# Attention with relative positions on one core: another order of the query blocks

## The chip, the cores and the metric

One core of one Trainium2 chip runs the whole program. Time is device time of one execution in microseconds; the kernel before is given as the median of its runs, and one more execution was profiled. Lower is better.

## The reference

A post-layer-norm transformer layer on x of shape 16 x 1024 x 256, in float32: attention with 16 heads of 16 features, causal, with relative position tables for keys and values, then a gated feed-forward layer whose weights are integers.

```
Q, K, V = (x @ W.T, split in 16 heads of 16)          # for Wq, Wk, Wv
idx     = clip(k - q, -256, 256) + 256                # relative distance
scores  = (Q K^T + einsum('qd,qkd->qk', Q, pek[idx])) / 4
attn    = softmax(where(k <= q, scores, -inf))
out     = attn V + einsum('qk,qkd->qd', attn, pev[idx])
x       = layernorm(x + out @ Wo.T)
x       = layernorm(x + (silu(x Wg^T) * (x Wu^T)) Wd^T)   # weights / 127
```

All distances below -256 share one row of each table. So only a band of 256 keys beside the diagonal needs a bias of its own, and the same band of probabilities a relative value.

## The kernel before, in words

Three functions run one after the other, each with its own program for every engine: `project` makes Q, K (in bf16 parts) and V and writes them to DRAM scratch; `attention` (line 268) reads them and writes the unnormalised output and its sums; `feed_forward` does the rest. Only `attention` is touched.

**Tiles.** `attention` works through 512 tiles: 16 batches, 4 groups of 4 heads each, 8 query blocks of 128 queries. A tile is one query block of the four heads of a group. Query block b needs its b+1 key blocks, so tiles differ in size: block 0 has one key block a head, block 7 has eight. `ORDER` (line 353) fixes the order of the blocks of a group; `q_block(k)` (line 355) reads the block of tile k from it. Buffers go by the position k, not by the block: the transposed probabilities `a_p_t` have a buffer for eight key blocks at even k and for four at odd k (line 320), and the far probabilities `a_far` one for five and one for one (line 315). So the blocks 7, 6, 5, 4 stand at even positions and 3, 2, 1, 0 at odd ones.

**What a tile needs.** TensorE multiplies Q by the relative key table (`biases`, line 692); ScalarE copies the result to `a_b_out` and SP writes it to `bias_scr` in DRAM (line 582). SP reads it back with rows shifted against each other (line 593), which turns distances into keys. GpSimd masks it (`mask`, line 653). TensorE makes the scores (line 688), VectorE adds the bias and takes the maximum (`maximum`, line 822: over the far blocks on line 834, over the last three on line 840), ScalarE takes the exponentials (lines 791 and 795). GpSimd puts the band of the probabilities together (`widen`, line 636), SP writes it to `prob_scr` (line 575) and reads it back shifted the other way as `a_band` (line 570). TensorE transposes the probabilities (line 755) and the band (line 762); VectorE and ScalarE copy the transposes to SBUF (`read_out`, line 499: VectorE on lines 511 and 517, ScalarE on line 798). TensorE multiplies them by V (`values`, line 703) and by the relative value table (`relative`, line 721). ScalarE copies the output to `a_o_t` (line 803) and SP stores it (line 612).

**What is done when.** Every engine runs the same steps k = 0, 1, 2, ... of four sub-steps u (one for each head), and a step mixes parts of several tiles. In step k are made: the scores, maximum and exponentials of tile k (TensorE and VectorE one head ahead); the biases of tile k+3, in sub-steps 0 and 2 (line 346); the transposes of tile k-1, a head in each sub-step; the band transposes of tile k-2 in sub-step 3 and of tile k-3 in sub-step 0 (line 347); two thirds of the values of tile k-2 in sub-steps 2 and 3, the last third of tile k-3 in sub-step 0 (line 348); the relative values and the output of tile k-3. Scores have two PSUM buffers (`a_s_ps`), used by the heads in turn. TensorE's work is in one fixed order, so it waits at line 759 with all that follows until the band has been read back.

**SP's queue.** In step k SP issues, in this order and each after its wait: the band read of tile k-2 (after its probabilities have landed, line 567), the write of the probabilities of tile k-1 (after `widen`), the bias write of tile k+3 (after ScalarE's second bias copy, sub-step 2), the bias read of tile k+2, one of the loads of the next group (q and k in the first four of eight steps, v in the fifth, lines 594 to 604), the store of tile k-3. A bias write moves 128 rows of `n` float32 values, `n` = 1024, or 512 for block 0 (`run_of`, line 396); the bias read 1152 or 512 a row, the write of the probabilities `n` + 128, the band read `n`. q and k loads are 384 KB in each of four steps, a v load 512 KB, a store 64 KB.

**The scratch.** `bias_scr` and `prob_scr` have four slots, tile k uses slot k % 4. The shifted reads also touch the pads between rows of `bias_scr`; before the first tile SP fills them with zeros (lines 550 to 554).

Of the kernel before, what the change touches and what calls it, by code (L numbers as in the profile page):

```python
# [12 lines left out]
P = 128  # L13
# [14 lines left out]
ROW = GRP * MAXD  # L28
WIDE = ROW + P
# [238 lines left out]
def attention(nc, qk_scr, v_scr, pek, pev, attn):  # L268
# [22 lines left out]
    with ExitStack() as ctx:  # L291
# [4 lines left out]
        bias_scr = nc.dram_tensor("bias_scr", (4, P + P * WIDE), F32).ap()  # L296
# [19 lines left out]
        prob = sb("a_prob", [P, 4, PROB_W])  # L316
        wide0 = sb("a_wide0", [P, P + GRP * P])
# [11 lines left out]
        pad_saved = sem("a_pad_saved")  # L329
# [20 lines left out]
        LOADS = ((0, 0),), ((1, 0),), ((0, 1), (0, 2)), ((1, 1), (1, 2))  # L350


        ORDER = (7, 3, 6, 2, 5, 1, 4, 0)

        def q_block(k):
            return ORDER[k % QB]

# [169 lines left out]
        def _(sp):  # L527
# [21 lines left out]
            sp.wait_ge(set_ready, SET)  # L549
            for slot in range(4):  # L550
                sp.dma_start(bias_scr[slot:slot + 1, 0:P], wide0[0:1, 0:P]).then_inc(pad_saved, 16)
                pads = bias_scr[slot, P:P + P * WIDE].rearrange("(q c) -> q c", c=WIDE)[:, ROW:WIDE]
                sp.dma_start(pads, wide0[:, 0:P]).then_inc(pad_saved, 16)
            sp.wait_ge(pad_saved, 16 * 8)

            def body(r, first, last):
# [608 lines left out]
def build(nc, x, wq, wk, wv, wo, pek, pev, wg, wu, wd, out):  # L1165
    nb, seq, dim = x.shape
    qk_scr = nc.dram_tensor("qk_scr", (2, nb * 2, 2, 3, P // 2, seq), BF16).ap()
    v_scr = nc.dram_tensor("v_scr", (nb * 4, seq, GRP * 2 * HD), F32).ap()
    attn = nc.dram_tensor("attn_scr", (nb * 2, 2, P, seq), F32).ap()
    project(nc, x, wq, wk, wv, pek, pev, qk_scr, v_scr)  # L1170
    attention(nc, qk_scr, v_scr, pek, pev, attn)
    feed_forward(nc, x, attn, wo, wg, wu, wd, out)
# [22 lines left out]
```

## Time and profile before

| | us |
|---|---|
| median of 3 runs | 5945.27 (5935.37 to 5958.6) |
| the profiled execution, its own time | 5937.08 |
| its span, first to last instruction | 5935.4 |
| attention, first to last maximum (line 840) | 452.3 to 4705.0 |
| TensorE busy over the span | 5156.7 (87%) |
| VectorE, ScalarE, GpSimd busy | 3809.4 (64%), 3447.7 (58%), 1838.5 (31%) |

Times in the rows are microseconds from the span's start unless marked ns. PE is TensorE's matmul, PEld its weight load, DVE is VectorE, ACT ScalarE, POOL GpSimd, SPq SyncE, which issues the DMAs. L762 is line 762 of the kernel. In a group of instructions x2048 is their number; what follows a bar is idle time of the engine just before them and what ended it. PEclk is TensorE's granted clock as a share of 2.4 GHz, the DMA share the mean busy share of the core's 16 DMA engines (it can read a little over 1). Busy times of TensorE hold the pipeline's own latency.

### The profile page before, as it was taken

The page shows a single profiled execution, that of the slowest core. Times are in us where ns is not written, and L with a number is a line of the kernel's source. Part 1 is how long each engine was busy: PE and PEld are TensorE (multiplying, and loading weights), DVE is VectorE, ACT ScalarE, POOL GpSimd, SP SyncE. Part 2 cuts the span into 40 slices and gives each one's busy share as a digit, 9 for nine tenths or more (in the row PEclk, how much of TensorE's full clock was granted, in tenths as well). Part 3 has the DMA queues.
Part 4 walks back from the last instruction along what each step waited for, and adds up shares of the span by engine and source line. Part 5 has one row for each costly group of instructions (what it writes and reads, how often), then busy time and mean ns, then how long its engine had stood idle before and what let it go on. Part 6 is the DMA issues. An engine that isn't in the chain of part 4 may idle for free. (4 is left out here: it accounts for less than half of the span.)

```text
span 5935.4 us, 143051 instructions
## 1 busy us (share of the span) xinstructions
PE 5156.7 (87%) x49460; PEld 3407.6 (57%) x49460; DVE 3809.4 (64%) x8777; ACT 3447.7 (58%) x7512; POOL 1838.5 (31%) x2516
## 2 busy tenths in 40 slices
PE   9977888888888888888888888888888799999999
PEld 5545555555555555555555555555555556666655
DVE  5546676676667766676667666776677645555554
ACT  4436777777777777777777777777677511111111
POOL 4443333333333333333333333333333211111111
PEclk9989999999999999999999999999999999999999
DMA  7888999999999999899999999899999711111111
GB/s 225 253 225 278 287 299 292 285 294 297 287 290 294 302 292 298 286 292 295 294 290 294 290 293 291 289 296 296 283 293 291 248 54 57 57 57 57 57 57 39
DMA packets 653784, 1417.28 MB, mean 239 GB/s; under 512 B 64004, under 2 KB 362088, under 8 KB 640872
## 3 DMA queue, kind: packets, MB, share of 16 engines
q1 hardware_dynamic: 653160, 1409.10, 75.7%
q8 instruction: 375, 6.14, 0.4%
q14 instruction: 249, 2.04, 0.1%
HBM read 737.46 MB, written 671.35 MB: 237 GB/s over the span
## 5 line engine op out<-in xcount | busy, mean ns | idle before, releaser
L791 ACT ACTIVATE a_prob<-a_neg_s,a_neg_max 128x384 f32<-128x384 f32 (+1 forms) x1792 | 1076.1, 601 | 275.1 <-DVE a_neg_max L840 255.8
L511 DVE COPY a_p_t<-a_t_ps 128x512 f32<-128x512 f32 (+3 forms) x1536 | 954.3, 621 | 258.5 <-PE a_t_ps L755 251.9
L688 PE MATMUL a_s_ps<-a_k,a_q 96*128 96x512 bf16 (+3 forms) x3072 | 860.1, 334 | 192.8 <-ACT a_far L795 178.2
L762 PE MATMUL a_t_ps<-a_ident,a_band 128*128 128x128 f32 x3840 | 630.6, 285 | 384.3 <-DMA a_band<-prob_scr 359.4
L798 ACT ACTIVATE a_b_out<-a_t_ps 128x512 f32<-128x512 f32 (+1 forms) x1024 | 582.2, 569 | 635.9 <-PE a_t_ps L698 632.7
L840 DVE CUSTOM_DVE_ANT_1 a_neg_s<-a_s_ps,a_bias,a_far_neg 128x384 f32<-128x384 f32 x1280 | 791.1, 618 | 237.3 <-DVE a_far_neg L834 237.3
L755 PE MATMUL a_t_ps<-a_ident,a_prob 128*128 128x128 f32 x5120 | 865.4, 276 | 0.2 <-DVE a_p_t L511 0.2
L834 DVE TENSOR_REDUCE a_far_neg<-a_s_ps 128x1 f32<-128x640 f32 (+4 forms) x1280 | 708.9, 554 | 220.5 <-PE a_s_ps L688 120.9
L716 PE MATMUL a_o_ps<-a_p_t,a_v 128*32 128x128 f32 x18432 | 832.1, 294 | 0.2 <-ACT a_o_t L803 0.2
L798 ACT ACTIVATE a_p_t<-a_t_ps 128x512 f32<-128x512 f32 (+3 forms) x1536 | 669.7, 436 | 155.2 <-PE a_t_ps L755 151.4
L795 ACT ACTIVATE a_far<-a_s_ps,a_neg_max 128x640 f32<-128x640 f32 (+4 forms) x1280 | 732.4, 572 | 0.0
L762 PEld LDWEIGHTS a_t_ps<-a_ident,a_band 128*128 128x128 f32 x3840 | 428.4, 144 | 519.9 <-issue 325.5
L659 POOL TENSOR_SCALAR_AFFINE_SELECT a_bias<-a_bias 128x512 f32<-128x512 f32 x384 | 243.6, 634 | 1439.5 <-DMA a_bias<-bias_scr 1402.5
L755 PE MATMUL a_t_ps<-a_ident,a_far 128*128 128x128 f32 x3840 | 653.7, 280 | 0.7 <-DVE a_p_t L511 0.5
L755 PEld LDWEIGHTS a_t_ps<-a_ident,a_prob 128*128 128x128 f32 x5120 | 612.8, 143 | 19.4 <-DVE a_p_t L511 0.4
L716 PEld LDWEIGHTS a_o_ps<-a_p_t,a_v 128*32 128x32 f32 x18432 | 452.3, 114 | 279.6 <-issue 264.8
L650 POOL TENSOR_TENSOR a_prob<-a_older,a_prob 128x640 f32<-128x640 f32 x384 | 593.2, 1545 | 32.0
L688 PEld LDWEIGHTS a_s_ps<-a_k,a_q 96*128 96x128 bf16 x3072 | 243.5, 97 | 519.9 <-ACT a_far L795 363.8
L1092 ACT ACTIVATE f_gate<-f_g_ps 128x512 f32<-128x512 f32 x192 | 114.7, 597 | 731.9 <-PE f_u_ps L1041 731.9
L517 DVE COPY a_band_t<-a_t_ps 128x512 f32<-128x512 f32 (+1 forms) x512 | 334.4, 653 | 285.6 <-PE a_t_ps L762 284.8
L755 PEld LDWEIGHTS a_t_ps<-a_ident,a_far 128*128 128x128 f32 x3840 | 460.6, 144 | 97.2 <-ACT a_b_out L798 46.5
L647 POOL TENSOR_SCALAR_AFFINE_SELECT a_older<-a_prob 128x512 f32<-128x512 f32 x384 | 243.6, 634 | 745.2 <-ACT a_far L795 616.4
(99 smaller groups left out, 6660.9 us busy)
## 6 DMA issues: line engine op xcount, KB each, us to landing
a_bias<-bias_scr SPq DMA_DIRECT2D x448, 576.0 KB, 6.2
prob_scr<-a_prob SPq DMA_DIRECT2D x448, 576.0 KB, 7.1
bias_scr<-a_b_out SPq DMA_DIRECT2D x448, 512.0 KB, 4.0
a_band<-prob_scr SPq DMA_DIRECT2D x448, 512.0 KB, 6.1
qk_scr<-p_parts SPq DMA_DIRECT2D x256, 192.0 KB, 3.4
v_scr<-p_v_out SPq DMA_DIRECT2D x256, 128.0 KB, 2.2
a_v<-v_scr SPq DMA_DIRECT2D x64, 512.0 KB, 7.0
attn_scr<-a_o_t SPq DMA_DIRECT2D x512, 64.0 KB, 6.4
```

Of the source, the lines that this page charges most:

```text
L511: copy(p_t[par][:, u, blocks[0] * P:(blocks[-1] + 1) * P], bank[:, 0:len(blocks) * P]) \
L517: copy(band_t[:, par, 2 * i:2 * i + 2, j:], by_head).then_inc(r_evac[i], 1)
L650: pool.tensor_tensor(slots(p, X_RAW, GRP + 1), (older if qb >= 2 else none)[:, :, :], slots(p, X_OWN - MAXD, GRP + 1), ALU.add).then_inc(w ...
L688: mm = pe.matmul(s_ps[:, u % 2, c:e], q_s[0:ROWS, g, u, qb * P:(qb + 1) * P], k_s[0:ROWS, g, u, c:e], start=True, stop=True)
L716: mm = pe.matmul(o_ps[h * VW:(h + 1) * VW, 0:P], v_s[:, g, j, h], p_t[par][:, h, j * P:(j + 1) * P], start=(j == 0), stop=False)
L755: mm = pe.transpose(bank[:, n * P:(n + 1) * P], prob_block(kk, u, b), ident[:, :])
L762: mm = pe.transpose(bank[:, n * P:(n + 1) * P], band_block(kk, 2 * i + n // 2, n % 2), ident[:, :])
L791: e = act.activation(near_prob(k, u, near(qb)), neg_s[:, u % 2, 0:w].rearrange("p (b c) -> p b c", c=P), ACT.Exp, bias=neg_max[:, u:u + 1] ...
L795: e = act.activation(far[par][:, u, 0:lo], s_ps[:, u % 2, 0:lo], ACT.Exp, bias=neg_max[:, u:u + 1])
L798: read_out(act, lambda o, i: act.activation(o, i, ACT.Copy), "act", r, k, u, first, last)
L834: dve.tensor_reduce(far_neg[:, u:u + 1], s_ps[:, u % 2, 0:lo], AX.X, ALU.max, negate=True).then_inc(far_max, 1)
L840: dve.tensor_tensor_reduce(by_block(neg_s[:, u % 2, 0:w]), by_block(s_ps[:, u % 2, lo:lo + w]), near_bias(par, u, near(qb)), -1.0, begin, ...
```

## The change

The order of the query blocks is another. Even positions keep 7, 6, 5, 4; the small blocks 3, 2, 1, 0 at the odd positions now come in rising order. The key blocks a head of the pairs (0, 1), (2, 3), (4, 5), (6, 7) were 12, 10, 8 and 6; they are 9 in each.

Block 0 stands at position 1 instead of 7, so its tiles use slot 1 of the scratch instead of slot 3. They are the first to use it, with shorter rows than the others. Therefore slot 1 is filled with zeros over whole rows (1152 values), and the source of the zeros is the first buffer of `a_prob`, which GpSimd has zeroed, instead of `a_wide`.

```diff
-        ORDER = (7, 3, 6, 2, 5, 1, 4, 0)
+        ORDER = (7, 0, 6, 1, 5, 2, 4, 3)
...
             for slot in range(4):
                 sp.dma_start(bias_scr[slot:slot + 1, 0:P], wide0[0:1, 0:P]).then_inc(pad_saved, 16)
-                pads = bias_scr[slot, P:P + P * WIDE].rearrange("(q c) -> q c", c=WIDE)[:, ROW:WIDE]
-                sp.dma_start(pads, wide0[:, 0:P]).then_inc(pad_saved, 16)
+                pads = bias_scr[slot, P:P + P * WIDE].rearrange("(q c) -> q c", c=WIDE)[:, 0 if slot == 1 else ROW:WIDE]
+                sp.dma_start(pads, prob[:, 0, 0:WIDE if slot == 1 else P]).then_inc(pad_saved, 16)
             sp.wait_ge(pad_saved, 16 * 8)
```

## Rows read from the trace of the kernel before

**Rows 1.** The page of the profiled execution, its first line.

```profile
span 5935.4 us, 143051 instructions
```

**Rows 2.** Busy time by stretch: the attention stage; the first line names the columns.

```profile
core 0: us, PE busy (x) PEld busy (x) DVE busy (x) ACT busy (x) POOL busy (x), PEclk, DMA share, GB/s
...
452.00:4705.00 4253.00, 3607.43 (x44138) 2466.61 (x44139) 2952.74 (x7417) 3095.41 (x6895) 1483.33 (x1726) 0.97 0.92 291
```

**Rows 3.** Busy time by stretch: one round of eight tiles, cut by tile.

```profile
3313.40:3321.70 8.30, 6.31 (x69) 3.47 (x68) 7.20 (x18) 6.22 (x14) 1.22 (x2) 1.00 0.85 290
3321.70:3329.30 7.60, 7.40 (x92) 5.45 (x93) 6.07 (x18) 6.87 (x17) 3.40 (x4) 1.00 0.96 269
3329.30:3338.70 9.40, 6.65 (x71) 4.31 (x69) 7.16 (x18) 8.54 (x18) 3.61 (x5) 1.00 1.01 308
3338.70:3349.30 10.60, 9.30 (x113) 6.80 (x114) 4.90 (x13) 5.25 (x11) 3.13 (x4) 0.84 0.88 274
3349.30:3356.70 7.40, 6.90 (x94) 4.61 (x92) 6.54 (x16) 5.87 (x14) 2.82 (x3) 1.00 1.01 267
3356.70:3365.60 8.90, 7.12 (x101) 5.26 (x102) 4.47 (x13) 5.64 (x14) 3.40 (x4) 1.00 1.01 367
3365.60:3372.30 6.70, 6.27 (x81) 3.98 (x79) 5.82 (x17) 5.45 (x14) 2.18 (x2) 1.00 0.83 236
3372.30:3379.90 7.60, 6.20 (x83) 4.54 (x83) 3.83 (x13) 4.63 (x14) 3.40 (x4) 1.00 0.98 344
```

**Rows 4.** Waits over the whole span: us in total, times, longest.

```profile
PE a_t_ps L762 <- DMA a_band<-prob_scr: 359.4, 288, 3.3
```

**Rows 5.** TensorE's instructions in order of time: start, duration, idle before in brackets.

```profile
3314.63 0.63 PE L762 MATMUL a_t_ps<-a_ident,a_band 128*128 128x128 f32 x4 [0.74 <-DMA a_band<-prob_scr]
...
3340.00 0.63 PE L762 MATMUL a_t_ps<-a_ident,a_band 128*128 128x128 f32 x4 [2.77 <-DMA a_band<-prob_scr]
3340.56 1.43 PE L716 MATMUL a_o_ps<-a_p_t,a_v 128*32 128x128 f32 x24
...
3358.44 0.63 PE L762 MATMUL a_t_ps<-a_ident,a_band 128*128 128x128 f32 x4 [1.74 <-DMA a_band<-prob_scr]
...
3359.78 0.86 PE L716 MATMUL a_o_ps<-a_p_t,a_v 128*32 128x128 f32 x24
3360.58 0.39 PE L698 MATMUL a_t_ps<-a_pk,a_q 96*128 96x256 bf16 x2
...
3373.43 0.63 PE L762 MATMUL a_t_ps<-a_ident,a_band 128*128 128x128 f32 x4 [1.13 <-DMA a_band<-prob_scr]
```

**Rows 6.** SP's transfers in order of time: start and duration of the issue.

```profile
3325.43 0.32 SPq L575 DMA_DIRECT2D prob_scr<-a_prob  x1
...
3331.82 0.37 SPq L570 DMA_DIRECT2D a_band<-prob_scr  x1
...
3348.53 0.32 SPq L582 DMA_DIRECT2D bias_scr<-a_b_out  x1
```

**Rows 7.** Groups by line and shape, 900 to 4600 us: count, busy us, mean ns.

```profile
L798 ACT ACTIVATE a_p_t<-a_t_ps 128x512 f32<-128x512 f32 x334 | 202.0, 605 | 16.2 <-PE a_t_ps L755 16.0
L798 ACT ACTIVATE a_p_t<-a_t_ps 128x128 f32<-128x128 f32 x336 | 91.5, 272 | 22.9 <-PE a_t_ps L755 22.8
L511 DVE COPY a_p_t<-a_t_ps 128x512 f32<-128x512 f32 x1000 | 688.6, 689 | 222.6 <-PE a_t_ps L755 216.8
L511 DVE COPY a_p_t<-a_t_ps 128x128 f32<-128x128 f32 x112 | 32.1, 286 | 0.0
L688 PE MATMUL a_s_ps<-a_k,a_q 96*128 96x384 bf16 x443 | 150.6, 340 | 11.2 <-ACT a_far L795 11.2
L688 PE MATMUL a_s_ps<-a_k,a_q 96*128 96x256 bf16 x441 | 123.2, 279 | 4.7
```

**Rows 8.** DMA issues: number, KB each, median us to landing.

```profile
prob_scr<-a_wide SPq DMA_DIRECT2D x64, 320.0 KB, 5.6
```

## The prediction

> **What bounds the kernel now.** I split the span first, because only the attention stage is touched: from 452 to 4705 us, 4253 us [rows 1, 2]. It makes 512 tiles, 64 rounds of the eight query blocks, so a round takes 66.5 us and 1 us a round is 64 us of the time. In this stretch no compute engine is full (TensorE 3607 us busy, ScalarE 3095, VectorE 2953), while the 16 DMA engines are busy 0.92 of it [rows 2]. The transfers are the nearest thing to a ceiling, and 0.08 of 4253 us, 340 us or 5.3 us a round, is all that any order could win from them.
>
> Then I cut one typical round at the start of each tile's maximum on VectorE. I call the pieces slots 0 to 7; they belong to blocks 7, 3, 6, 2, 5, 1, 4, 0 [rows 3]. Two kinds alternate. In the big slots (0, 2, 4, 6) VectorE and ScalarE work through the scores and TensorE has room (6.31 us of 8.30 in slot 0). In the small slots (1, 3, 5, 7) TensorE is nearly full (7.40 of 7.60 us, 9.30 of 10.60). That is because a tile's transposes run one step after its scores: every small slot carries the transposes of the big block before it. A pair of tiles is therefore no unit of work; a step mixes parts of four tiles.
>
> Slots 1 to 5 run with the DMA engines at 0.96, 1.01, 0.88, 1.01 and 1.01; slots 6, 7, 0 at 0.83, 0.98 and 0.85 [rows 3]. So there is a **loaded stretch**, in which the q, k and v loads of the next group are also moved, and a light one.
>
> The waits show how transfers become time: TensorE stands before its band transposes (line 762) until the band has come back, 288 times, 359.4 us in all, 5.6 us a round [rows 4]. In the round shown these are 0.74 us in slot 0, 2.77 in slot 3, 1.74 in slot 5 and 1.13 in slot 7 [rows 5]. The granted clock shows a second cost: after the wait of 2.77 us slot 3 has a mean of 0.84, part of it at 1.2 instead of 2.4 GHz, and 24 matmul records take 1.43 us where they take 0.86 elsewhere [rows 3, 5].
>
> The wait of slot 3 belongs to block 7. Its probabilities go out at 3325.43 us, the band is read back from 3331.82 on [rows 6], and TensorE goes on at 3340.00 [rows 5]. SP issues all of the stage's transfers, one after the other, and I take it that they are served about in that order. Ahead of that read then stand: the band of the tile before, these probabilities, the bias write and read of the next step, and a load. Whatever makes one of them longer makes this wait longer.
>
> **The change, part by part.** The same instructions run, with the same shapes and the same sums over a round; only their neighbours differ. The new slots belong to 7, 0, 6, 1, 5, 2, 4, 3.
>
> *Big slots.* In slot 0 the transposes of block 3 are now copied out in place of those of block 0: two ScalarE copies of 605 instead of 272 ns (0.67 us more) and two VectorE copies of 689 instead of 286 ns (0.81 us more) [rows 7]. Slot 2 is the mirror. Slot 6 takes three blocks for two and slot 4 two for three, a third of that. Both engines have idle time there (7.20 and 6.22 busy of 8.30 us [rows 3]), but each copy stands between two links of the chain score, maximum, exponential. Bounds 0 and 0.81; I take half: +0.4, -0.4, -0.2, +0.2 us for slots 0, 2, 4, 6.
>
> *Small slots*, where TensorE's own work counts. A block of scores is worth 340 - 279 = 61 ns a head [rows 7], and three of a tile's four heads lie in its slot: 0.18 us a block. A block of values is 8 records; 24 take 0.80 us from start to next start, so 0.27 us. Four band transposes take 0.56 us, so the half band of block 0 saves 0.28 us [rows 5].
> - Slot 1, block 0 for block 3: three blocks of scores less (-0.5), two blocks of values of the tile before more (+0.5), a whole band for half (+0.3): +0.3.
> - Slot 3, block 1 for 2: one block of scores less (-0.2), two of values less (-0.5), half a band (-0.3): -1.0.
> - Slot 5, block 2 for 1: +0.2 - 0.3 = -0.1.
> - Slot 7, block 3 for 0: +0.5 and one block of values +0.3: +0.8.
>
> The bounds are these numbers and zero, where TensorE happens to wait anyway. In the light stretch they count; in slot 3 the wait may swallow the saving.
>
> *Transfers.* Block 0 moves less: its bias write, probability write (320 KB [rows 8], 576 for the others) and band read are 256 KB smaller, its bias read 320 KB. The stage moves 291 GB/s at a share of 0.92, so 316 GB/s when busy [rows 2]: 0.83 us for 256 KB and 1.04 us for 320. The Trainium skill (DMA: Bandwidth & Descriptors, Anatomy of one DMA) lets data move at 436 GB/s above a fixed cost, which would make 256 KB worth 0.60 us, and the waits below a quarter shorter; the row decides here, since it has every shape of this kernel in it.
>
> Where the savings lie is what changes. Before, the small band stands just ahead of block 7's own way out and back (slot 1), the small bias write in step 4 and the small bias read in step 5, just ahead of the bands for which slots 6 and 7 wait. After, the small bias write and read fall into steps 6 and 7, where the DMA engines have room (0.83), and the small probabilities and band into steps 2 and 3, behind block 7's band. So:
> - Slot 2 waits for block 3's band, now whole and 0.83 later, of which about 0.4 isn't covered: with -0.4 from above, 0.
> - Slot 3: block 7's band comes 0.83 later, and slot 1 is 0.3 longer: wait +0.5, work -1.0, sum -0.5.
> - Slots 4 and 5: the bias write that precedes block 6's band is issued at 3348.53, at the very end of slot 3 [rows 6], so it moves with the slot; -0.2 shorter in slot 4 comes back as wait in slot 5. Sum -0.1.
> - Slot 6: a whole bias write ahead of its band, 0.83 less what is hidden: +0.3, with +0.2 from above +0.5.
> - Slot 7: a whole bias read ahead, 1.04, less slot 6's 0.5 and some cover: +0.3, with +0.8 of work +1.1.
> - Slot 0: the smaller bias write ahead takes away most of its 0.74: -0.5, with +0.4 from above -0.1.
> - Slot 1: +0.3.
>
> Sum: 0 - 0.5 - 0.1 + 0.5 + 1.1 - 0.1 + 0.3 = +1.2 us a round, 64 rounds: +77 us.
>
> *Once only.* The zeros for slot 1 of the bias scratch are 128 rows of 1152 values in place of 128, 524 KB more: 1.7 us at 316 GB/s, and SP waits for them before its first transfer. The last tile is block 3 instead of block 0, with its longer way out: by the two differences of 0.83 us and the four longer score rounds, some 4 us. Together +6 us. The other pads have another source tile and the same size: nothing.
>
> The profiled execution took 5937 us (span 5935.4), 8 us below the median of the runs. 5937 + 77 + 6 = 6020, and 8 more on the scale of the median: I say **6025 us**, 1.3% slower. Ends of this case: with all half-covered terms at zero and slot 7's work half hidden some +0.4 us a round, 5975; with slot 0's 0.8 and every transfer term in full some +2.4, 6105.
>
> **The rivals.**
> - *Levelling wins (faster).* Blocks 7 and 3 together are the heaviest pair, and behind them the DMA engines stand idle: 0.15 of 8.30 us in slot 0 and 0.12 of 10.60 in slot 3, 2.5 us a round [rows 3]. If slots 0 and 1 get shorter as the pair gets lighter, the next bias transfers are issued sooner, the queue stays full and the wait of slot 3 shrinks. It decides when slot 1 gets shorter than its 7.60 us. Half of the 2.5 us is 80 us: 5870; all of it 5790. The Trainium skill (Perfetto Trace Analysis, Optimization Strategy) says the same in general: where the most-contended engine changes over time, interleaving the regimes can help. By that rule this change wins. Against it: TensorE fills slot 1 to 7.40 of 7.60 us with block 7's transposes, which stay there, and slot 0 gets no shorter. Chance 0.25.
> - *Nothing comes of it.* Slot 7 has 1.13 us of wait and its additional work may run where that was; savings and delays then cancel to under 0.4 us a round: 5930 to 5970. For it: most terms come in pairs of opposite sign. Chance 0.2.
> - *Slower*, as forecast: the load of the transfers moves from the light stretch into the loaded one and the work the other way. Chance 0.55.
>
> **How the numbers follow.** About 0.5%, 30 us, is what a measurement of this kernel can tell from no change. The three cases give faster 0.25, same 0.2, slower 0.55. The range from 5880 to 6105 takes in the likeliest case's ends (5975 to 6105 by itself), the middle case and the nearer part of the fast one; about 0.15 lies below and 0.05 above.
>
> **What would show it.** Right: cut the same way, a round of the changed kernel is near 67.7 us; slot 7 grows by about 1 us and slot 6 by half of one, slot 3 keeps a wait of 3 us or more with a granted clock below 1, the DMA share of the stage falls from 0.92 to about 0.90. Wrong: slot 1 well below 7.6 us, the wait of line 762 under 359 us in all, or a DMA share of 0.94 and more; then levelling has won. If slot 7 isn't longer, the work that I put there was hidden.

## The result and the profile after

The changed kernel takes 6100.40 us (median of 4 runs, 6079.19 to 6103.62) against 5951.94 us before: ratio 1.0233, 95% interval 1.0212 to 1.0253. It is slower, by nearly twice the 1.3% forecast, and 5 us below the upper end of the range (6105). The profiled execution took 6103.62 us.

The changed kernel's span with its mean granted clock, and the same line of the kernel before:

```profile
core 0: 6101.9 us, clock 0.946
...
core 0: 5935.4 us, clock 0.972
```

Its attention stage and a round of it, cut as in [rows 3], so the eight lines belong to blocks 7, 0, 6, 1, 5, 2, 4, 3 (the columns are those of [rows 2]):

```profile
452.00:4880.00 4428.00, 3715.31 (x44194) 2563.11 (x44194) 2963.59 (x7420) 3121.93 (x6902) 1482.12 (x1725) 0.93 0.88 280
...
2098.80:2107.40 8.60, 7.18 (x81) 4.78 (x80) 7.88 (x16) 6.84 (x14) 2.81 (x3) 1.00 0.67 230
2107.40:2115.70 8.30, 8.02 (x106) 6.14 (x104) 3.96 (x14) 6.50 (x15) 3.40 (x4) 1.00 0.87 228
2115.70:2124.50 8.80, 5.91 (x79) 3.51 (x79) 6.93 (x17) 5.81 (x13) 0.63 (x1) 1.00 1.03 328
2124.50:2134.80 10.30, 8.64 (x104) 6.64 (x105) 4.33 (x14) 5.65 (x13) 3.40 (x4) 0.83 0.87 273
2134.80:2143.60 8.80, 5.56 (x62) 3.40 (x60) 6.14 (x17) 7.29 (x17) 2.92 (x4) 1.00 0.94 281
2143.60:2154.00 10.40, 9.37 (x92) 7.00 (x93) 4.76 (x12) 4.44 (x11) 3.19 (x4) 0.67 0.80 295
2154.00:2161.40 7.40, 6.68 (x85) 4.43 (x84) 6.23 (x18) 6.37 (x16) 3.40 (x4) 1.00 0.91 307
2161.40:2168.90 7.50, 7.26 (x90) 4.77 (x91) 6.01 (x16) 5.89 (x17) 3.40 (x4) 1.00 0.85 279
```

Its waits over the whole span, the line that answers to [rows 4]:

```profile
PE a_t_ps L762 <- DMA a_band<-prob_scr: 450.6, 251, 4.0
```

Three things are to be seen. The DMA engines are less busy (0.88, before 0.92 [rows 2]). That says no more than the time does: the same transfers over the longer stage give 0.92 x 4253 / 4428 = 0.88. By slots they are busy 0.67 to 1.03, before 0.83 to 1.01 [rows 3], so nothing was levelled. TensorE waits longer for the band: 450.6 us, before 359.4 [rows 4]. And its clock is lower: in slot 5 a mean of 0.67, which means two thirds of the slot at 1.2 GHz, where slot 5 of [rows 3] has 1.00. By the mean clocks, (1 - 0.946) x 2 x 6101.9 = 659 us were run at 1.2 GHz; the kernel before has a clock of 0.972 over 5935.4 us, so 332 us.

TensorE's instructions in the same round, as in [rows 5]:

```profile
2117.57 0.63 PE L762 MATMUL a_t_ps<-a_ident,a_band 128*128 128x128 f32 x4 [2.15 <-DMA a_band<-prob_scr]
...
2126.16 0.63 PE L762 MATMUL a_t_ps<-a_ident,a_band 128*128 128x128 f32 x4 [2.02 <-DMA a_band<-prob_scr]
2126.72 1.49 PE L716 MATMUL a_o_ps<-a_p_t,a_v 128*32 128x128 f32 x24
...
2144.63 1.09 PE L762 MATMUL a_t_ps<-a_ident,a_band 128*128 128x128 f32 x4 [2.87 <-DMA a_band<-prob_scr]
2145.65 1.08 PE L716 MATMUL a_o_ps<-a_p_t,a_v 128*32 128x128 f32 x16
2146.67 0.50 PE L688 MATMUL a_s_ps<-a_k,a_q 96*128 96x384 bf16 x1
2147.10 1.51 PE L716 MATMUL a_o_ps<-a_p_t,a_v 128*32 128x128 f32 x24
...
2161.46 0.63 PE L762 MATMUL a_t_ps<-a_ident,a_band 128*128 128x128 f32 x4 [0.39 <-DMA a_band<-prob_scr]
```

A wait of 2.15 us is new at the head of slot 2: the whole band of block 3. After the waits in slots 3 and 5, 24 records take 1.5 us; in [rows 5] they take 1.43 in slot 3 and 0.86 in slot 5. In slot 5 the band transposes themselves are slow (1.09 us in place of 0.63), so there the clock had fallen during the wait.

One round can deceive, so I cut all of them: every slot begins with the first VectorE instruction of a tile's maximum (line 834, for blocks 0 to 2 line 840) and I took the mean of 60 rounds, the first two and last two left out. The wait for the band is TensorE's idle time before line 762 that the band's landing ended; the rows "at 1.2 GHz" are the part of a slot in which the granted clock was 1.2 GHz. All in us:

| | slot 0 | 1 | 2 | 3 | 4 | 5 | 6 | 7 | round |
|---|---|---|---|---|---|---|---|---|---|
| before | 8.29 | 8.12 | 8.46 | 10.02 | 7.89 | 9.24 | 7.01 | 7.58 | 66.60 |
| changed | 8.62 | 7.97 | 9.18 | 10.00 | 8.36 | 10.09 | 7.21 | 7.87 | 69.29 |
| forecast difference | -0.1 | +0.3 | 0 | -0.5 | -0.2 | +0.1 | +0.5 | +1.1 | +1.2 |
| measured difference | +0.33 | -0.15 | +0.72 | -0.02 | +0.47 | +0.85 | +0.20 | +0.29 | +2.69 |
| wait for the band, before | 0.59 | 0.03 | 0.36 | 1.90 | 0.19 | 1.81 | 0.22 | 0.56 | 5.66 |
| wait for the band, changed | 0.04 | 0 | 1.58 | 2.02 | 0.22 | 2.78 | 0.05 | 0.49 | 7.17 |
| at 1.2 GHz, before | 0.06 | 0.17 | 0.23 | 1.93 | 0 | 1.31 | 0 | 0.06 | 3.75 |
| at 1.2 GHz, changed | 0 | 0 | 0.97 | 3.31 | 0.22 | 4.49 | 0 | 0 | 8.99 |

### The profile page after: what moved, and what is told of

Read it like the earlier page. It is cut to its first block and busy times, and to the rows that moved or that the text cites. A ratio compares the mean times of both kernels' runs of the same rounds, so it can differ in the third digit from the quotient of the medians.

```text
span 6101.9 us, 143053 instructions
## 1 busy us (share of the span) xinstructions
PE 5255.8 (86%) x49460; PEld 3500.1 (57%) x49460; DVE 3817.1 (63%) x8777; ACT 3471.4 (57%) x7512; POOL 1837.2 (30%) x2516
## 5 line engine op out<-in xcount | busy, mean ns | idle before, releaser
L762 PE MATMUL a_t_ps<-a_ident,a_band 128*128 128x128 f32 x3840 | 648.9, 292 | 465.5 <-DMA a_band<-prob_scr 450.6
L688 PE MATMUL a_s_ps<-a_k,a_q 96*128 96x512 bf16 (+3 forms) x3072 | 873.1, 339 | 195.2 <-ACT a_far L795 172.0
L716 PE MATMUL a_o_ps<-a_p_t,a_v 128*32 128x128 f32 x18432 | 893.0, 312 | 0.5 <-ACT a_o_t L803 0.5
L762 PEld LDWEIGHTS a_t_ps<-a_ident,a_band 128*128 128x128 f32 x3840 | 458.6, 149 | 552.1 <-issue 435.8
L755 PE MATMUL a_t_ps<-a_ident,a_far 128*128 128x128 f32 x3840 | 667.3, 284 | 0.6 <-DVE a_p_t L511 0.3
L716 PEld LDWEIGHTS a_o_ps<-a_p_t,a_v 128*32 128x32 f32 x18432 | 487.3, 121 | 304.4 <-issue 287.7
L755 PEld LDWEIGHTS a_t_ps<-a_ident,a_far 128*128 128x128 f32 x3840 | 477.8, 146 | 104.3 <-DVE a_p_t L511 21.6
```

The source lines that it names most:

```text
L688: mm = pe.matmul(s_ps[:, u % 2, c:e], q_s[0:ROWS, g, u, qb * P:(qb + 1) * P], k_s[0:ROWS, g, u, c:e], start=True, stop=True)
L716: mm = pe.matmul(o_ps[h * VW:(h + 1) * VW, 0:P], v_s[:, g, j, h], p_t[par][:, h, j * P:(j + 1) * P], start=(j == 0), stop=False)
L755: mm = pe.transpose(bank[:, n * P:(n + 1) * P], prob_block(kk, u, b), ident[:, :])
L762: mm = pe.transpose(bank[:, n * P:(n + 1) * P], band_block(kk, 2 * i + n // 2, n % 2), ident[:, :])
```

## The experiments

Two theories stood after the result. **T**, transfers: block 0's smaller transfers left the places where TensorE waits behind them. **W**, work and clock: the big steps 2 and 4 carry the transposes of one and two blocks in place of four and three, TensorE has less to do there, its clock falls and slots 3 and 5 pay. Ratios are to the kernel before, with 95% intervals.

### Two other orders

```diff
-        ORDER = (7, 3, 6, 2, 5, 1, 4, 0)
+        ORDER = (7, 1, 6, 2, 5, 3, 4, 0)
```

> Order 7, 1, 6, 2, 5, 3, 4, 0: block 0 keeps its place of before, the other small blocks rise as after the change. Theory T (the changed kernel is slower because block 0's smaller transfers left the steps in which the DMA engines are full): as before, 5920 to 5980 us. Theory W (it is slower because the big steps 2 and 4 carry the transposes of one and two blocks in place of four and three, TensorE has less to do there, its granted clock falls and slots 3 and 5 pay): step 2 now has two blocks in place of four, step 4 three as before, so about half of the change's 150 us: 6000 to 6050, and the halved clock of slot 3 in nearly every round.

The second is an edit of the changed kernel:

```diff
-        ORDER = (7, 0, 6, 1, 5, 2, 4, 3)
+        ORDER = (7, 0, 6, 3, 5, 2, 4, 1)
```

> Order 7, 0, 6, 3, 5, 2, 4, 1: block 0 has the place of the changed kernel, the other small blocks fall as before. Theory T: as slow as the changed kernel, 6070 to 6120 us. Theory W: step 2 carries one block's transposes (as changed), step 4 four (more than before), so slot 3 pays and slot 5 doesn't: 6000 to 6050.

Measured: 6004 us, 1.006 (1.0034 to 1.0087), and 6051 us, 1.0138 (1.0109 to 1.0167). The first is near W by its median, the second between the two theories. Neither theory is enough alone: the order with block 0 early costs more (in it the other three also stand one place later), the order of the others with block 0 last less, and both together (0.6 + 1.4%) nearly make the 2.3%.

By slots neither order did what W said. Slot 3 was to pay in both, and takes 9.89 and 10.13 us (before 10.02). Slot 5 was not to pay in the second, and takes 10.43 and 10.00 (before 9.24), with 3.19 and 2.90 us a round at 1.2 GHz (before 1.31). So the number of transposes in steps 2 and 4 does not decide alone where the clock falls.

### More work for TensorE in steps 2, 4 and 6

```diff
                                     mm = pe.transpose(bank[:, n * P:(n + 1) * P],
                                                       prob_block(kk, u, b), ident[:, :])
+                                if q_block(kk) < 3:
+                                    for n in range(q_block(kk) + 1, 4):
+                                        mm = pe.transpose(bank[:, n * P:(n + 1) * P], prob_block(kk, u, 0), ident[:, :])
                                 mm.then_inc(t_mm, 1)
```

> The changed kernel, in which the small blocks 0, 1, 2 transpose their first key block again until each head has four transposes; the additional results lie in unused columns of the same PSUM bank and nobody reads them. Nothing else is added, so it is pure additional work of TensorE, six transposes a head and round. Theory W: the granted clock stays up in slots 3 and 5 and the time falls in spite of the work, to 5980 to 6060 us. Theory T: the clock isn't what costs, 6095 to 6180.

> Control: the kernel before with the same additional transposes for blocks 2, 1, 0 (steps 4, 6 and 0). Theory W: only slot 5's halved clock can gain, since step 4 gets one more transpose a head and steps 2 and 3 nothing; slots 6 and 0 pay a little: 5930 to 5980 us. If additional transposes gain for another reason than the clock, they gain as in the changed kernel: 5880 or less.

Measured: 6021.6 us, 1.0106 (1.0069 to 1.0143): 79 us faster than the changed kernel by doing more. On the old order, where the same transposes stand in steps 4, 6 and 0: 5949 us, 0.9987 (0.997 to 1.0005), no difference. Span and clock of the filled changed kernel:

```profile
core 0: 6020.1 us, clock 0.971
```

Its wait for the band (the line has moved to 765):

```profile
PE a_t_ps L765 <- DMA a_band<-prob_scr: 395.1, 269, 3.8
```

Slots 2 to 5 of one of its rounds, columns as before:

```profile
1491.30:1500.50 9.20, 7.07 (x93) 4.81 (x91) 6.89 (x16) 6.07 (x13) 0.63 (x1) 1.00 1.03 316
1500.50:1509.20 8.70, 7.34 (x107) 5.70 (x105) 4.38 (x14) 5.68 (x13) 3.41 (x4) 1.00 0.99 307
1509.20:1517.20 8.00, 6.36 (x70) 4.28 (x68) 6.15 (x17) 7.35 (x17) 2.77 (x3) 1.00 0.95 272
1517.20:1527.10 9.90, 8.36 (x93) 5.90 (x94) 4.79 (x12) 4.65 (x12) 3.40 (x4) 0.83 0.96 347
```

Slot 2 has 93 matmul records in place of 79 and TensorE 7.07 us busy in place of 5.91; slot 3 then runs at 1.00 and takes 8.7 us in place of 10.3. In the mean of the rounds, slot 3 falls from 10.00 to 9.09 us, slot 5 from 10.09 to 9.21, the time at 1.2 GHz from 8.99 to 4.04 us a round, and no other slot changes by more than 0.25. So the clock is a cause, worth 79 us or somewhat more: the fill's own cost isn't known on this order. The waits shrink too (450.6 to 395.1 us); that TensorE arrives later at the band can be the reason, and no run tells this apart. On the old order the fill raised the clock as well (0.971 to 0.976 in its runs, 0.964 to 0.971 in those of the kernel before taken with them), and the time stayed: what the clock gave back there, if anything, the additional work took.

### Block 0's transfers made whole

```diff
+            def extra(i):
+                if made[i]:
+                    sp.wait_ge(more[i], 16 * made[i])
+                made[i] += 1
+                w = (WIDE if i == 1 else ROW) - 4 * P
+                if i in (0, 2):
+                    sp.dma_start(more_scr[i, :, 0:w], none.rearrange("p h c -> p (h c)")[:, 0:w]).then_inc(more[i], 16)
+                else:
+                    sp.dma_start(more_in[:, i // 2, 0:w], more_scr[i, :, 0:w]).then_inc(more[i], 16)
...
                         sp.dma_start(moved_band(k - 2), src).then_inc(p_loaded[par], 16)
+                        if q_block(k - 2) == 0:
+                            extra(3)
```

and likewise behind the write of the probabilities (2), the bias write (0) and the bias read (1).

> The kernel before with block 0's transfers made whole: right behind each of its four transfers (bias write and read, write of the probabilities, band read) stands another one that moves what is missing, 256, 320, 256 and 256 KB, between a scratch of its own and SBUF. Nobody waits for them but SP, eight steps later. Theory T: most of the change's loss comes back in the old order, 6040 to 6130 us, and the waits of line 762 rise from 359 to 430 us or more. Theory W: transfers in these places were covered, 5950 to 6010, the granted clock as before (0.97).

> The changed kernel with block 0's transfers made whole in the same way as in the run on the old order, where that cost 2.05%. If block 0's smaller transfers stand where they save nothing in the changed order (theory T), this one takes the changed kernel's time, 6090 to 6140 us, and the two orders with whole transfers lie within 50 us of each other. If they save as much as in the old order, 6200 to 6240.

Measured: on the old order 6084 us, 1.0205 (1.0178 to 1.0232); on the changed order 6124 us, 1.028 (1.0252 to 1.0307). The same additional bytes cost 124 us where block 0 stood, and 23 us, with overlapping intervals, where it stands now. So T holds for block 0: its smaller transfers are worth about 2% in the old place and next to nothing in the new one. What is missing moves in transfers of its own, so their issues are in these prices too. The old order with whole transfers, span and clock:

```profile
core 0: 6073.7 us, clock 0.960
```

Its wait for the band, now line 789:

```profile
PE a_t_ps L789 <- DMA a_band<-prob_scr: 440.0, 286, 4.1
```

The changed order with whole transfers, the same line:

```profile
PE a_t_ps L789 <- DMA a_band<-prob_scr: 467.5, 265, 4.3
```

On the old order the wait rises by 81 us, as T said, on the changed one by 17. On the old order the clock falls with it, which T did not say: longer waits bring TensorE to 1.2 GHz without any change of its work. By slots, 2 and 7 grow most there, by 0.59 us each (8.46 to 9.05, 7.58 to 8.17); slot 3 grows by 0.40. In slots 7 and 3 the wait for the band grows by as much or more (+0.67 and +0.53), in slot 2 only by half of it (+0.28).

### Both made equal

> The changed order with both equalisers: additional transposes for blocks 0, 1, 2 and whole transfers for block 0. If place of the transfers (T) and clock (W) together explain the change, the two orders take the same time now: this within 30 us of the old order treated in the same way, both near 6050. If something else in the order costs, this one stays slower by 50 us or more.

> The old order with both equalisers: 6040 to 6085 us (whole transfers alone gave +2.05%, additional transposes alone -0.13%). See the changed order for what the comparison tells.

Measured, with both edits: 6056 us on the changed order (1.0176, 1.0146 to 1.0206), 6042 us on the old one (1.0135, 1.0107 to 1.0163), 15 us apart with overlapping intervals. Both profiles have a clock of 0.967. What the order costs is gone, as far as the noise tells, when neither the transfers nor the number of transposes differ. With whole transfers the fill gains on the old order too, 6084 to 6042 us, where the clock had fallen (0.960, with the fill 0.967). The two causes overlap, since a longer wait also lowers the clock: 79 and about 100 us are more than the 148 measured. But it is the sums that are equal (68.39 us a round on the changed order, 68.50 on the old), not the slots: slot 3 takes 8.74 and 10.41 us, slot 4 8.75 and 7.89, slot 2 9.51 and 9.00. The other differences of the two orders are still there, and cancel.

### Moving loads instead of blocks

```diff
-        LOADS = ((0, 0),), ((1, 0),), ((0, 1), (0, 2)), ((1, 1), (1, 2))
+        LOADS = {0: ((0, 0),), 1: ((0, 1), (0, 2)), 4: ((1, 0),), 5: ((1, 1), (1, 2))}
+        LOAD_V = 7
...
-                    pe.wait_ge(qk_loaded[g], 16 * 6 * (r + k // TILES + 1))
+                    pe.wait_ge(q_loaded[g], 16 * 3 * (r + k // TILES + 1))
```

and the first scores of a group wait for `k_loaded` in the same way. (By the code, before it q is loaded in steps 0 and 2 and k in steps 1 and 3; the first expectation misnames them.)

> Old order, the loads of the next group moved: q in steps 0 and 1, k in steps 4 and 5 (were 2 and 3), v in step 7 (was 4), with a semaphore for q and one for k. Theory T: the transfers of steps 2 and 3, 2.5 us at 316 GB/s, go where the DMA engines have room, the waits of slots 3 and 5 shrink by 1 us or more together: 5830 to 5920 us, waits of line 762 under 300. If only the sum of the transfers counts, not the step: 5930 to 5970.

> The changed order with the same moved loads. Theory T: the same relief of steps 2 and 3, and with shorter waits the clock falls less often: 5950 to 6040 us. If only the sum counts: 6080 to 6120.

> Old order, moved loads and additional transposes. With the moved loads alone the halved clock stands in slots 1, 6, 7 and 3, and the additional transposes lie in steps 4, 6 and 0, ahead of most of them. Theory W: 5880 to 5920 us, faster than both kernels, granted clock 0.97 or more. If the clock of these slots costs nothing: 5925 to 5945, as the moved loads alone.

Measured: 5935 us on the old order, 0.9958 (0.9937 to 0.998), with waits for the band of 344.4 us, and 6090 us on the changed one, 1.021 (1.0185 to 1.0235). Both miss T's ranges. Here T's wider form, that a transfer moved out of a full step is a gain, fails: slot 5 of the old order falls from 9.24 to 7.55 us, but slot 1 grows from 8.12 to 9.32 and slot 6 from 7.01 to 8.26. The wait moved to other bands (slot 5's from 1.81 to 0.05 us, slot 1's from 0.03 to 0.86, slot 6's from 0.22 to 1.45), and the time at 1.2 GHz with it; the mean clock is 0.966. The fill on top, whose steps 0 and 6 lie ahead of these slots, gives **5897 us, 0.9896 (0.9875 to 0.9917)**, faster than both kernels, as W said. Its span and clock:

```profile
core 0: 5905.2 us, clock 0.978
```

Its wait for the band, now line 768:

```profile
PE a_t_ps L768 <- DMA a_band<-prob_scr: 312.3, 269, 3.2
```

### Block 0 in a third place

> Order 7, 3, 6, 2, 5, 0, 4, 1: blocks 3 and 2 keep steps 2 and 4 filled as before, block 0 stands at position 5, so its small bias write and read fall into steps 2 and 3 (ahead of the bands for which slots 4 and 5 wait) and its small probabilities and band into steps 6 and 7. Theory T: gain at slot 5, up to 1 us, against 0.8 us lost at slot 3, where the whole band of block 1 now goes ahead of block 7's: 5920 to 5990 us. Theory W alone: as before, 5935 to 5975.

Measured: 5924 us, 0.9942 (0.9916 to 0.9968), a little faster than before and inside T's range: slot 5 falls from 9.24 to 7.83 us, slots 2 and 6 grow by 1.0 and 0.9. Slot 3, where T put a loss of 0.8, falls by 0.55, so T was right in the sum and at slot 5 only.

## Why the prediction was right, and where it was not

The sign held, and so did its ground: the change moves block 0's savings out of the places where TensorE waits behind them (whole transfers cost 124 us there, 23 now). The signs of levelling did not come: slot 1 is 7.97 us, before 8.12, and the waits of line 762 rose. The rule of the Trainium skill (Perfetto Trace Analysis, Optimization Strategy) that interleaving regimes can help did not help here: the pairs were levelled, the steps were not.

That the sum came so near is in good part luck. The forecast put +1.6 us a round into slots 6 and 7, which grew by 0.49 together; slots 0, 2, 4 and 5, forecast at -0.2 together, grew by 2.37. Of the signs named, only the clock below 1 in slot 3 and the lower DMA share came; slots 6 and 7 fell short, and slot 3's wait was 2.02 us in place of 3 or more. The round grew by 2.69 us, more than the +2.4 behind the range's upper end. The time is inside because the medians lie 148 us apart and the profiled executions 166. (The terms add up to 6028, not 6025, which matters little.)

The size forecast is about half of the one measured, and the terms that failed are these.
- **Slots 3 and 5 had no term for the clock.** The prediction saw 1.2 GHz after a long wait, and left it out of the sum. Slot 3 ran without any time at 1.2 GHz in 28 of the 60 rounds before and in 19 now, and takes 9.08 and 8.21 us in these: 0.87 less, 0.38 of it by a shorter wait, so about half of the -1.0 of work was there (rounds picked by their clock: a comparison, no test). But the other rounds, at 10.8 us before and now, are 41 in place of 32, and the mean stays at 10.00. Slot 5 was forecast +0.1 and grew by 0.85. Its 7 rounds without 1.2 GHz are no longer than the 42 before (8.48 us, before 8.57); those with it take 10.30, and they are 53 of 60, before 18. The fill takes back all of the 0.85.
- **Slot 2, "about 0.4 isn't covered".** Its wait for block 3's whole band is 1.58 us in the mean, before 0.36, and the slot grew by 0.72 in place of 0.
- **Slot 5's wait.** The forecast had +0.2 there; it grew from 1.81 to 2.78 us. What lengthens it was not tried alone.
- **Slot 7, +0.8 of work and +0.3 of wait.** It grew by 0.29. The work came as priced: TensorE is busy 7.37 us of the slot in the mean of the rounds, 6.53 before. But 0.55 of these 0.84 us run in time in which TensorE stood idle before. That was the argument of the rival without an effect, and for this slot it was largely right, though the idle time was not the wait for the band, as the rival had it: that wait is 0.49 us, before 0.56.
- **Slot 3's wait, +0.5.** It grew by 0.1 in the mean, 1.90 to 2.02 us (the 2.77 of [rows 5] and the 2.02 of the round shown are single rounds). That slot 2, longer by its own wait, starts slot 3 later, so that block 7's band comes no later against it, would explain this; no run tried it alone.
- **Slot 0: +0.33**, for copies priced at +0.4 and a shorter wait at -0.5. The wait did go (0.59 to 0.04 us), but the slot got no shorter by it. The price of the copies stays open: with two blocks to copy out there (block 1 last) the slot takes 8.40 us in one order and 8.16 in another, with four 8.62.
- **Once only, +6 us.** There is none. The maxima begin 1.2 us earlier than before and the time after the last of them is the same within 1 us.

Slot 4's +0.47 was not settled: the fill leaves it at 8.28 us, and no run changed it alone. TensorE stands idle there for 2.78 us in the mean, before 0.89, and waits for the band in only 0.22 of it. Slots 1 and 6, 0.45 and 0.3 us below their forecasts, were not looked into either.

## What to carry to other kernels

Balance what really meets in one step, on each engine and in the queue; a pair in a list of tiles is no such thing when a tile's work is spread over several steps (no run here balanced the steps). A smaller transfer showed in the time only where somebody waits behind it. Where TensorE waits in every round, price the lower clock of what follows: here useless transposes ahead of the wait gained 1.3% on the changed order, and nothing on the old one.

## What the runs showed that I had not expected

In the changed kernel TensorE's clock fell in 55 of 60 rounds, before in 44 (in slot 5 in 53, before in 18), around waits for the band that were mostly 2 to 3 us long and 4.0 at most, in a kernel where it is busy 86% of the span. 24 more transposes a round, whose results nobody reads, brought the mean clock from 0.946 to 0.971.
